# Two attentions: the context projected at the end of the step before, and x turned behind the products of the values

## The edit

The product of the context leaves the head of step b, where it was made for batch b + 1, and becomes the last product of step b, for batch b + 2; one for batch 0 stands ahead of the steps. x's turn for batch b + 1 moves behind the products of the values, and waits for ScalarE's copy of the keys and values. ScalarE waits for x's turn only ahead of the copy of x turned, no longer ahead of the copy of the keys and values.

```diff
--- before.py
+++ after.py
@@ -415,11 +415,11 @@
                 par, p, pp, s, t = m % 2, b + 1, 1 - m % 2, b - 1, b - 2
                 if isin(p):
                     act.wait_ge(kv_r, p + 1)
-                    act.wait_ge(xt_r, p + 1)
                     if not early(p):
                         act.wait_ge(kpad_r, 2 * (p - 1))
                         act.wait_ge(vaug_r, p - 1)
                     act.activation(k.kvraw[:, pp, :], IN[:, 0:256], ACT.Copy).then_inc(kvc_r, 1)
+                    act.wait_ge(xt_r, p + 1)
                     if not early(p):
                         act.wait_ge(q_r, p - 1)
                     act.activation(k.xnT[:, pp, :], IN[:, 384:512], ACT.Copy).then_inc(xtc_r, 1)
@@ -546,6 +546,14 @@
 
         @block.tensor
         def _(pe):
+            def project_context(b, par):
+
+                pe.wait_ge(ctx_in[par], 8 * (b - par) + 16)
+                if b:
+                    pe.wait_ge(qc_r, b)
+                after(pe, res_r, b - 3)
+                pe.matmul(IN[:, 0:256], k.ctxc[:, par, :], k.wkv[n][:], start=True, stop=True).then_inc(kv_r, 1)
+
             def step(b, m):
                 par, p, pp, s, t = m % 2, b + 1, 1 - m % 2, b - 1, b - 2
 
@@ -565,16 +573,6 @@
                             pe.wait_ge(exp_r, QUADS * s + q - 1)
                         pe.matmul(ST[q % 2][:], k.kd[(m - 1) % KD][:, q, :], k.q2exp[pp][:, q, :, :], start=True,
                                   stop=True).then_inc(st_r, 1)
-                if isin(p):
-
-                    pe.wait_ge(ctx_in[pp], 8 * (p - pp) + 16)
-                    if not early(p, 1):
-                        pe.wait_ge(qc_r, p)
-                    if not early(t, 1):
-                        pe.wait_ge(res_r, t)
-                    pe.matmul(IN[:, 0:256], k.ctxc[:, pp, :], k.wkv[n][:], start=True, stop=True).then_inc(kv_r, 1)
-                    pe.wait_ge(xn_r, p + 1)
-                    pe.transpose(IN[:, 384:512], k.xn[:, pp, :], k.ident[:]).then_inc(xt_r, 1)
                 if isin(t):
                     pe.wait_ge(vaug_r, t + 1)
                     if not early(t, 1):
@@ -586,6 +584,10 @@
                             mm = pe.matmul(PV[SLOTS * j:SLOTS * (j + 1), q * S:q * S + S],
                                            k.vaug[par][:, PER * q + j, :], k.pt[q][:, j, :], start=True, stop=True)
                         mm.then_inc(pv_r, 1)
+                if isin(p):
+                    pe.wait_ge(kvc_r, p + 1)
+                    pe.wait_ge(xn_r, p + 1)
+                    pe.transpose(IN[:, 384:512], k.xn[:, pp, :], k.ident[:]).then_inc(xt_r, 1)
                 if isin(b):
                     pe.wait_ge(kexp_r[par], 32 * (b - par) + 64)
                     pe.wait_ge(q1_r, b + 1)
@@ -640,6 +642,9 @@
                     for i, stage in routed(b):
                         slot_read(pe, r, i, stage)
                     turn(pe, TQ, k.qpad[pp], k.identr, qtr_r)
+                if isin(p + 1):
+                    project_context(p + 1, par)
+            project_context(0, 0)
             steps(pe, step)
             if n == 0:
                 route_pe(pe, r, 0, ROWS)
```

## The program it belongs to

```python
# layer 0; layer 1 has biases and a rotary turn of q and k, and no mask
q = (layernorm(x) @ WQ.T).reshape(N, ql, 16, 8)
k = (ctx @ WK.T).reshape(N, kl, 16, 8)
v = (ctx @ WV.T).reshape(N, kl, 16, 8)
compat = einsum('nqhk,nlhk->nhql', q, k) / sqrt(8)
weights = softmax(where(causal, compat, -inf))
x = x + einsum('nhqk,nkhv->nqhv', weights, v).reshape(N, ql, 128) @ WO.T + bO
```

## The kernel as it stood

| | before |
|---|---|
| time, median of 3 | 716.13 us |
| profiled execution: its time, its span | 717.97 us, 716.3 us |
| TensorE busy | 601.1 us (84%) |
| VectorE busy | 526.1 us (73%) |
| ScalarE busy | 361.4 us (50%) |
| GpSimd busy | 370.1 us (52%) |
| mean granted clock of TensorE | 0.921 |

### Its profile

The page is one execution under the profiler, slowest core; times in us unless marked ns, Lnnn a source line. Parts: engine busy times, 40 slices in busy tenths (PEclk is TensorE's granted clock), DMA queues, the critical chain, the costliest instruction groups (busy, mean ns, idle before and its releaser), DMA issues. The chain is left out here.

```text
span 716.3 us, 12774 instructions
## 1 busy us (share of the span) xinstructions
PE 601.1 (84%) x3731; PEld 476.2 (66%) x3746; DVE 526.1 (73%) x1171; ACT 361.4 (50%) x862; POOL 370.1 (52%) x721
## 2 busy tenths in 40 slices
PE   1689988886689979985887888886799999999993
PEld 0456665564457767763665656664799999999972
DVE  2557779787377878866687778783998988777775
ACT  1256666463467757751366665653213444444442
POOL 2345777563254423447355667630814656666563
PEclk9999999899689989995599898896999999999998
DMA  3363333132000000002454223220000000000000
GB/s 92 72 185 71 77 65 71 41 64 41 0 1 0 1 0 2 1 0 70 111 157 125 60 59 65 60 53 16 0 1 2 9 8 2 8 8 2 8 9 15
DMA packets 47332, 29.20 MB, mean 41 GB/s; under 512 B 6288, under 2 KB 46240, under 8 KB 46752
## 3 DMA queue, kind: packets, MB, share of 16 engines
q1 hardware_dynamic: 47264, 28.39, 16.7%
HBM read 10.54 MB, written 1.05 MB: 16 GB/s over the span
## 5 line engine op out<-in xcount | busy, mean ns | idle before, releaser
L1381 DVE SCALAR_TENSOR_TENSOR qkv<-bank,ex,qkv 128x384 f32<-128x384 f32 x240 | 135.2, 612 | 26.5 <-PE bank L1062 24.9
L1354 POOL TENSOR_TENSOR x_res<-x_res,scaled 128x128 f32<-128x128 f32 x192 | 88.7, 462 | 66.1 <-ACT scaled L1465 51.6
L1465 ACT ACTIVATE scaled<-bank,w_over_den 128x128 f32<-128x128 f32 x224 | 63.2, 374 | 72.0 <-PE bank L1062 72.0
L1060 PE MATMUL bank<-proj_qkv_high,tT_high 128*128 128x384 f32 x256 | 90.2, 352 | 5.9 <-DVE qkv L1381 3.6
L475 DVE TENSOR_REDUCE negm<-bank 128x4 f32<-128x512 f32 x128 | 82.4, 682 | 13.8 <-PE bank L559 13.7
L412 ACT ACTIVATE pt<-bank 128x512 f32<-128x512 f32 x128 | 69.9, 599 | 36.4 <-PE bank L566 36.1
L1062 PE MATMUL bank<-proj_qkv_high,tT_low 128*128 128x384 f32 x256 | 87.3, 341 | 0.0
L1061 PE MATMUL bank<-proj_qkv_low,tT_high 128*128 128x384 f32 x256 | 86.9, 340 | 0.0
L1084 POOL TENSOR_TENSOR z_low<-hw,z_high 128x512 fp32r<-128x512 f32 x32 | 41.3, 1292 | 76.9 <-ACT z_high L1152 76.9
L566 PE MATMUL bank<-q2exp,kd 128*128 128x512 f32 x128 | 55.7, 487 | 17.1 <-ACT pt L412 10.0
L559 PE MATMUL bank<-kexp,q 128*128 128x512 f32 x128 | 66.3, 573 | 3.1 <-DMA kexp<-kd 2.2
(11 more groups left out here) (216 smaller groups left out, 1421.2 us busy)
## 6 DMA issues: line engine op xcount, KB each, us to landing
kexp<-kd SPq DMA_DIRECT2D x128, 64.0 KB, 2.0
q2exp<-q SPq DMA_DIRECT2D x128, 64.0 KB, 2.0
proj_qkv<-in_proj_qkv SPq DMA_DIRECT2D x4, 768.0 KB, 4.7
ctxc<-in_ctxT SPq DMA_DIRECT2D x32, 64.0 KB, 2.2
ew<-in_ew SPq DMA_DIRECT2D x2, 1024.0 KB
x_res<-in_x SPq DMA_DIRECT2D x1, 1024.0 KB, 4.8
proj_o<-in_proj_o SPq DMA_DIRECT2D x1, 1024.0 KB, 5.3
out_y<-x_res SPq DMA_DIRECT2D x8, 128.0 KB, 1.9
```

Of the source, the lines that this page charges most:

```text
L1060: pe.matmul(out, xh, wh, start=True, stop=False)
L1354: pool.tensor_tensor(into, start, part[:, c, :], ALU.add).then_inc(sidechain_r, 1)
L1381: dve.scalar_tensor_tensor(acc, bank, gate, acc, ALU.mult, ALU.add).then_inc(sum_r, 1)
L1465: mm = act.activation(k.scaled[n % 2][:, c, :], tile(out_bank(UNITS * p + u), c), ACT.Identity, scale=k.wo16[:, p % 2, t, e:e + 1])
```

## A guess before measuring

TensorE and VectorE were taken to share the bound in both attentions. A gross gain of 4.3 us (1.6 plus 2 to 3) less about 1.2 left near 3 us: 713.0 us forecast, range 709.5 to 717.0.

## On the chip

New time over old: 0.9953, so close to no change.

The changed kernel takes 712.35 us (median of 22 runs, 709.26 to 718.61) against 716.22 us of the kernel before (22 runs, 713.19 to 718.77). The ratio is 0.9953 with a 95% interval of 0.9934 to 0.9972. Times 716.22 us that is a gain of 3.4 us, between 2.0 and 4.7. The ratios here are those on record for each comparison; they need not be the quotient of the two medians, which is 0.9946 here.

The account below looks back on a forecast made before the run.

Parts of the forecast that it names:

- Starts: First attention's start: table load near 13.6 us instead of 15.77, keys 2 us earlier, queries 1.5; counted 1.6 us gain.
- Worth almost nothing where nothing delays x: Plain steps: copying keys and values without waiting for x's turn gains almost nothing, as ScalarE was the limit.
- TensorE pushed back 0.1 to 0.2 us in each of eight steps with a weight chunk, 1 to 1.5 us in sum: Weight-chunk steps: x's turn waits for ScalarE's copy and delays TensorE; idle time in the second attention hides its part.
- 2 to 3 us of the ten waits, with the second attention's start: ScalarE's ten waits for x's turn, 17.8 us idle: 0.3 us gained each, 2 to 3 us with the second attention's start.
- The way to the slower side: Late copy of value products makes TensorE's turns wait about 0.3 us in 32 steps, ending near 722 us; slower 0.08.

Follow-up runs that it names:

- the freed copy without the move: Changed kernel with x's turn moved back ahead of the value products, still waiting for the key and value copy: 726.8 us, ratio 1.0108 to the kernel before.

## Review

### Why the prediction was right, and where it missed

**The outcome.** The forecast was 713.0 us with a range of 709.5 to 717.0; 712.35 us was measured, a ratio of 0.9953 (0.9934 to 0.9972). A gain near 3 us was forecast, 3.4 us came. The direction was argued rightly, and so was the start of the first attention as its source; that the sum came so near is in part luck, since its terms of 2 to 3 us of waits and of about 1.2 us of cost aren't borne out below and a cost of 0.74 us was left out.

**The main cause.** The one part of the gain that a run of its own shows is at the start of the first attention. The load of ScalarE's activation table, 1.28 us, stood at 15.77 us, between x's turn (its transposition on TensorE) and the first copy of keys and values, and the keys and queries of the first batch waited behind it; now it runs at 10.41 us, in idle time. With one small copy ahead of the steps of the old kernel, which moves the table load and nothing else, the first scores came 1.26 us sooner after the attention's start and the ratio was 0.9956 (0.9924 to 0.9989). In the changed kernel the first scores come 1.72 us sooner in the first attention (13.93 us, now 12.21) and 0.70 us sooner in the second (13.91, now 13.21), which has no table load and gains by the freed copy: with the new order for the first batch alone it is 13.22 us there, with the table load alone moved 13.90.

What isn't shown is that the starts make up the whole 3.4 us. In the one profiled execution of each kernel the last copy of keys and values comes only 0.74 us sooner in the first attention and 0.22 us in the second. The new order for the first batch of each attention alone gave 0.9973 (0.9939 to 1.0007), and the change with that batch put back to the old order 0.9982 (0.9946 to 1.0018): both intervals hold no change as well as a gain of over 3.8 us, so they don't divide the gain between the starts and the other steps. The page "ScalarE: Activation LUTs" of the Trainium skill, section "What ACT_TABLE_LOAD costs", gives about 1283 ns for the load; the trace agrees with 1.28 us.

**Starts: right, with the place of the table load missed.** The prediction had the load begin near 13.6 us, once the context product was done. It began at 10.41. In the three kernels with one wait ahead of the first copy (the changed one, the new order for the first batch alone, the freed copy without the move) the load ran ahead of that wait, at 10.05 to 10.42 us; in the three with two waits it ran behind both, at 15.50 to 15.77. Why it is placed so isn't shown. It made no odds: VectorE took up the first keys at 15.63 us, after x's normalised tile, 1.6 us after their copy had ended at 14.04. Keys came 1.92 us earlier (2 forecast), queries 1.53 (1.5), and the first scores 1.71 by the clock of the trace (1.6). What the prediction didn't see is that most of this is given back before the attention ends.

**"Worth almost nothing where nothing delays x": right as far as shown.** From a plain step to one seven steps on, the copies of keys and values lie 60.34 us apart, 60.52 before. With the first batch of each attention put back to the old order, the rest of the change gave 0.9982 (0.9946 to 1.0018), which can't be told from zero, nor from a gain of up to 3.9 us. One reading beneath was off: the prediction took ScalarE for the limit, as the copy began just when the one ahead of it ended (0.60 us after its start). Now the copy begins at 60.48 us, 0.48 after that start and before the end of the one ahead of it (60.59), so ScalarE wasn't the limit. The old copy began 0.09 us after the end of x's turn (61.17 us), the new one 0.08 after the end of the context product (60.40): x's turn had held it back by 0.12 us.

**"TensorE pushed back 0.1 to 0.2 us in each of eight steps with a weight chunk, 1 to 1.5 us in sum": the delay came, the loss isn't seen.** In a step in which ScalarE converts a piece of weights ahead of the copy, the copy ends at 121.21 us and x's turn begins at 121.26. From the context product to the first scores it is 1.88 us there (119.57 to 121.45), 1.74 before (120.53 to 122.27), so TensorE is 0.14 us late; in a plain step it is 1.78 against 1.74. But the seven steps above hold such steps and took 60.34 us against 60.52: the 0.14 us don't lengthen the steps.

**"2 to 3 us of the ten waits, with the second attention's start": not shown.** The prediction took 17.8 us in which ScalarE had waited for x's turn, in ten waits, and counted 2 to 3 us of them as gain. Of this the traces show only that the first scores of the second attention come 0.70 us sooner, and 0.22 us of that is left at its last copy. Where the rest of the timed 3.4 us comes from stays open.

**A cost that the prediction didn't have.** x's turn now waits for ScalarE's copy, and in the first steps there are no value products to fill that wait. For batch 2 of the first attention the timeline of after shows

```profile
32.95 1.22 PE L555 MATMUL bank<-wkv,ctxc 128*128 128x256 f32 x2 [3.69 <-DMA ctxc<-in_ctxT]
...
34.65 0.47 PE L590 MATMUL bank<-ident,xn 128*128 128x128 f32 x1 [0.47 <-ACT kvraw L421]
...
34.99 0.99 PE L567 MATMUL bank<-kexp,q 128*128 128x512 f32 x1
```

and the old kernel with the new order for batch 0 alone

```profile
33.32 1.22 PE L578 MATMUL bank<-wkv,ctxc 128*128 128x256 f32 x2 [4.02 <-DMA ctxc<-in_ctxT]
...
34.34 0.42 PE L582 MATMUL bank<-ident,xn 128*128 128x128 f32 x1
...
34.62 0.99 PE L562 MATMUL bank<-kexp,q 128*128 128x512 f32 x1
```

From the context product to the scores it is 2.04 us in one and 1.30 in the other, which is also the old kernel's (34.88 to 36.18). So 0.74 us of the first start's gain is given back there. The second attention shows the same at its batch 2, 1.77 us (342.27 to 344.04) against 1.03 before (343.28 to 344.31). By the copy of batch 3 the changed kernel is 0.94 us ahead of before, counted from the attention's start, and the old kernel with the new order for batch 0 alone 2.39 us.

**The way to the slower side.** The prediction named a late copy of the value products, for which TensorE's turns of them would wait some 0.3 us in each of 32 steps. The late copy came: from the context product to it, it is 2.13 us in a plain step (1.83 before) and 2.23 in the step with a piece of weights (1.84 before). The wait didn't: TensorE's turns begin 2.88 us after the context product in the plain step and 2.98 in the other (2.84 before in both), right behind its other products.

**What holds the change together.** The two halves of the change can't be had singly. With the freed copy but x's turn ahead of the value products, TensorE waits for the copy, 17.5 us in 26 waits against 0.9 in 2, and the ratio was 1.0108 (1.0054 to 1.0163). With x's turn behind the value products but the copy still waiting for it, VectorE waits for keys 53.2 us instead of 27.6, and the ratio was 1.0329 (1.0278 to 1.0381). The wait of x's turn for the copy is there because both touch one bank. By the Trainium skill, "PSUM — Partial Sum Buffer", section "PSUM bank collisions raise a hardware error", engines must be kept apart by bank and quadrant and not by address; no run here shows it, as none lets them meet. The context product as last of a step moved nothing in a plain step: TensorE comes from the queries' turns to it directly, in the old kernel as in the new (60.42 and 59.75 us in a plain step).

### What to carry to other kernels

Look at the first pass through a pipeline by itself: a wait that costs nothing in the steps can hold a table load and the whole first chain. A small activation ahead of the first wait brought the table load into idle time here, and cost nothing that the times show. Follow an early start to the end of its stage before counting it as gain. When a wait is moved from one engine to another, find what fills it in every step, the first ones too, where the products that should cover it aren't there yet.

### What the runs showed that I had not expected

**The clock takes part of an early start back.** The score products take 0.99 us at TensorE's lower clock (1.2 GHz) and 0.58 at the upper (2.4 GHz). Before, they take 0.99 at 24.37 to 39.12 us, 0.65 at 40.00 and 0.58 at 44.96. After, the timeline shows

```profile
26.21 0.58 PE L567 MATMUL bank<-kexp,q 128*128 128x512 f32 x1
...
34.99 0.99 PE L567 MATMUL bank<-kexp,q 128*128 128x512 f32 x1
...
38.80 0.95 PE L567 MATMUL bank<-kexp,q 128*128 128x512 f32 x1
```

and before, for the product that answers to the last of these,

```profile
40.00 0.65 PE L559 MATMUL bank<-kexp,q 128*128 128x512 f32 x1
```

TensorE reached the upper clock at 26 us, waited 3.69 us for the context of batch 2, and was at the lower clock again by 34.99 us. The windows of after (their length, then the busy time of each engine, TensorE first; the granted clock is the third column from the end) say the same:

```profile
26.00:32.00 6.00, 1.90 (x12) 1.18 (x10) 4.02 (x8) 1.41 (x3) 1.21 (x3) 0.78 0.44 102
32.00:38.00 6.00, 4.57 (x15) 3.08 (x15) 1.97 (x4) 0.94 (x3) 0.91 (x5) 0.50 0.68 163
```

The lead of after over before is 2.19 us at the copy of batch 2 (36.41 and 34.22) and 0.93 at that of batch 3 (44.07 and 43.14). Of the 1.26 us lost, 0.74 is the wait of x's turn above. Some 0.3 is the clock: at the last of these products the lead is 1.20 us (40.00 and 38.80), and at the product behind it, once before's took 0.65 us and after's 0.95, it is 0.89 (40.48 and 39.59). The rest, some 0.2, was never a lead in TensorE's work: the old copy of batch 2 waited for x's turn as well. "TensorE: Matmul & The Clock Gate" of the Trainium skill, in "What's actually happening", has the same two levels, 1.2 GHz after idle time and 2.4 GHz after sustained work; the two durations, 0.99 and 0.58, and the fall behind the wait of 3.69 us agree.

**The granted clock of a window can be wrong at a start.** For 12 to 26, 26 to 32 and 32 to 38 us the windows of before give a clock of 1.00, while its score products there take 0.99 us, the length of the lower clock. The products' own durations are the safer sign.

**The spread of one kernel.** The same program ran from 709.26 to 718.61 us, more than twice the gain, with mean clocks from 0.910 to 0.927. One trace of each kernel doesn't settle a gain of this size either: at the last copy of keys and values of the first attention the new order for the first batch alone is 1.50 us ahead of before (143.04 us from the start, 144.54) and the whole change 0.74, though the recorded ratio of the whole change is the better one.
